# Row-maximum units dealt unevenly over the key steps of an attention stage

**Trace summary.** One profiled execution on the slowest core, in us unless ns is written; L12 is line 12 of the kernel. 1 busy time (PEld: TensorE's weight loads), 2 busy tenths in 40 slices (PEclk: granted clock), 3 DMA queues, 4 the chain that ended last, 5 costly groups with the idle time before them and its releaser, 6 DMA issues. The chain is left out here.

```text
span 4118.9 us, 62117 instructions
## 1 busy us (share of the span) xinstructions
PE 3733.3 (91%) x17724; PEld 2220.5 (54%) x17724; DVE 2366.2 (57%) x4632; ACT 1540.5 (37%) x2628; POOL 1978.2 (48%) x977
## 2 busy tenths in 40 slices
PE   6889999499699999999999999999996659999998
PEld 3677777377444444444434444444432448888887
DVE  3344534344498787777777777778851852222222
ACT  2111111122016565555656555656665111111111
POOL 1343443343216666565656666666665543333333
PEclk8899999799769999999999999999998889999999
DMA  6432231445620222211222212222001951000000
GB/s 228 130 113 70 70 108 46 147 169 196 181 61 12 58 58 61 58 39 28 60 58 58 61 23 45 60 58 58 12 9 58 317 179 42 31 31 31 31 31 31
DMA packets 178959, 320.84 MB, mean 78 GB/s; under 512 B 53795, under 2 KB 70339, under 8 KB 168775
## 3 DMA queue, kind: packets, MB, share of 16 engines
q1 hardware_dynamic: 170437, 311.39, 26.3%
q10 hardware_dynamic: 8256, 6.29, 0.6%
HBM read 219.44 MB, written 103.95 MB: 79 GB/s over the span
## 5 line engine op out<-in xcount | busy, mean ns | idle before, releaser
L1293 POOL TENSOR_TENSOR probs<-probs 128x1024 f32<-128x1024 f32 x512 | 1221.0, 2385 | 868.2 <-ACT probs L1194 868.2
L1194 ACT ACTIVATE probs<-ps 128x512 f32<-128x512 f32 x2048 | 1127.0, 598 | 768.6 <-PE ps L1115 473.2
L1231 DVE TENSOR_REDUCE mx<-ps 128x1 f32<-128x512 f32 x1344 | 886.4, 685 | 183.2 <-PE ps L1109 183.2
L1115 PE MATMUL ps<-q,k 128*128 128x512 f32 x2048 | 898.4, 444 | 39.1 <-ACT probs L1194 29.9
L1109 PE MATMUL ps<-k,q 126*128 126x512 f32 x2048 | 847.3, 427 | 52.2 <-DMA v<-v_d 32.0
L1115 PEld LDWEIGHTS ps<-q,k 128*128 128x128 f32 x2048 | 382.2, 188 | 811.3 <-ACT probs L1194 688.1
L1227 DVE CUSTOM_DVE_ANT_0 trash<-ps,wide 128x512 f32<-128x512 f32 x704 | 475.1, 687 | 157.5 <-PE ps L1109 130.1
L1125 PE MATMUL ps<-probs,v 128*32 128x512 f32 x4096 | 548.9, 608 | 7.3 <-ACT cx L1178 6.8
L1109 PEld LDWEIGHTS ps<-k,q 126*128 126x128 f32 x2048 | 403.8, 197 | 150.4 <-DVE mx L1227 47.6
L1801 POOL TENSOR_TENSOR u_lo<-u,u_hi 128x512 fp32r<-128x512 f32 x128 | 176.0, 1377 | 447.9 <-DVE u_hi L1751 447.9
L1252 DVE TENSOR_TENSOR ps<-ps,wt 128x256 f32<-128x256 f32 (+2 forms) x704 | 306.4, 439 | 138.3 <-PE ps L1115 136.8
(11 more groups left out here) (213 smaller groups left out, 4817.8 us busy)
## 6 DMA issues: line engine op xcount, KB each, us to landing
rb<-ratio_d SPq DMA_DIRECT2D x128, 128.0 KB, 4.4
q<-q_hi_d SPq DMA_DIRECT2D x32, 512.0 KB, 8.2
k<-k_hi_d SPq DMA_DIRECT2D x32, 512.0 KB, 10.7
ctx_t_d<-cx SPq DMA_DIRECT2D x128, 128.0 KB, 2.3
x<-x_d SPq DMA_DIRECT2D x16, 1024.0 KB, 5.6
xk<-in_x_t SPq DMA_DIRECT2D x8, 1024.0 KB, 11.4
xt<-in_x_chunks SPq DMA_DIRECT2D x8, 1024.0 KB, 7.9
y<-in_x_tiles SPq DMA_DIRECT2D x8, 1024.0 KB, 5.5
```

The source lines that it names most:

```text
L1115: pe.matmul(st(u, t, a), k[:, u, a, kt * P:(kt + 1) * P], q[:, u, a, qc * CH:(qc + 1) * CH], start=True, stop=True).then_inc(st_mm, 1)
L1194: act.activation(pe_ring[:, t % RING, a, :], st(u, t, a), ACT.Exp).then_inc(exp_done, 1)
L1231: dve.tensor_reduce(out, s1(u, e), AX.X, ALU.max).then_inc(unit_max, 1)
L1293: pool.tensor_tensor(pp[:, d % ADDED, :, :], pe_ring[:, 2 * d % RING, :, :], pe_ring[:, (2 * d + 1) % RING, :, :], ALU.add).then_inc(added, 1)
```

**Starting point.**

| | before |
|---|---|
| time, median of 3 (lowest to highest) | 4124.98 us (4122.06 to 4125.69) |
| profiled execution: its own time, and its span | 4120.69 us, 4118.9 us |
| busy over the span: TensorE, VectorE, ScalarE, GpSimd | 3733.3, 2366.2, 1540.5, 1978.2 us |
| within 2100 to 3100 us (attention): TensorE, VectorE, ScalarE, GpSimd | 969.13, 767.75, 608.32, 624.76 us |
| granted clock of TensorE in that stretch, share of full speed | 1.00 |
| attention's first and last band add start at | 1204.8 us, 3160.8 us |

**Reference program.**

```python
scores = jnp.einsum('bqhd,bkhd->bhqk', qh, kh) / np.float32(np.sqrt(hd))
bias = rel_table[_rel_bucket(n)]                # differs from a constant only near the diagonal
scores = scores + jnp.transpose(bias, (2, 0, 1))[None]
attn = jax.nn.softmax(scores, axis=-1)
ctxv = jnp.einsum('bhqk,bkhd->bqhd', attn, vh).reshape(Bb, n, hid)
```

**Patch.** The 128 units of a pair are dealt as a list `COUNT` over the steps: one in each of the 22 band steps, two in each of the 42 others, and the 22 that are then left over as a third unit in 22 of the 42, spread evenly. `FIRST` holds the number of a step's first unit. Steps 56 to 63 now hold 12 units instead of 16, so 12 units of pair 1 are computed ahead of pair 0. In a step with one unit it comes behind both score matmuls (and both band adds); in one with two or three the first comes between the score matmuls and the rest behind.

```diff
--- before.py
+++ after.py
@@ -962,7 +962,6 @@
         NQC = S // CH
         STEP = NQC * QB
         UNITS = 2 * QB * NCH
-        PER = UNITS // STEP
         EARLY = 8
         LOOPS = (PAIRS - 2) // SETS
         RB = 3
@@ -1032,12 +1031,20 @@
             ADDS.append(n_adds)
             n_adds += 2 if segment(t) else 0
 
+        COUNT = [1 if segment(t) else 2 for t in range(STEP)]
+        plain = [t for t in range(STEP) if not segment(t)]
+        extra = UNITS - sum(COUNT)
+        for i in range(extra):
+            COUNT[plain[i * len(plain) // extra]] += 1
+        LATE = sum(COUNT[STEP - EARLY:])
+        FIRST = [LATE + sum(COUNT[:t]) for t in range(STEP - EARLY)] + [sum(COUNT[STEP - EARLY:t]) for t in range(STEP - EARLY, STEP)]
+
         def units_of(n, u, t):
 
-            ahead, at = (1, t + EARLY) if t < STEP - EARLY else (2, t + EARLY - STEP)
+            ahead = 1 if t < STEP - EARLY else 2
             if isinstance(n, int) and n + ahead >= PAIRS:
                 return []
-            return [(n + ahead, (u + ahead) % SETS, PER * at + i) for i in range(PER)]
+            return [(n + ahead, (u + ahead) % SETS, FIRST[t] + i) for i in range(COUNT[t])]
 
         TAKE_AT = {(c + 1) * QB + 2: c for c in range(NQC - 1)}
 
@@ -1141,10 +1148,13 @@
                 pe.wait_ge(m_in, n * 128 + 128 + START)
                 for t in range(STEP):
                     units = units_of(n, u, t)
-                    for a in range(2):
-                        scores(n, u, t, a)
-                        if units:
-                            unit(*units[a])
+                    between = min(max(len(units) - 1, 0), 1)
+                    scores(n, u, t, 0)
+                    for e in units[:between]:
+                        unit(*e)
+                    scores(n, u, t, 1)
+                    for e in units[between:]:
+                        unit(*e)
                     if t == 1 and begun:
                         product(n - 1, (u - 1) % SETS, DUOS - 1)
                     if t == 2 and begun:
@@ -1159,7 +1169,7 @@
             pe.wait_ge(const_done, 9 + START)
             for e in range(UNITS):
                 unit(0, 0, e)
-            for e in range(PER * EARLY):
+            for e in range(LATE):
                 unit(1, 1, e)
             pair(0, 0)
             with pe.Fori(0, LOOPS) as i:
@@ -1255,11 +1265,15 @@
             def pair(n, u):
                 for t in range(STEP):
                     units = units_of(n, u, t)
-                    for a in range(2):
-                        if segment(t):
-                            add_band(n, u, t, a)
-                        if units:
-                            unit(*units[a])
+                    between = min(max(len(units) - 1, 0), 1)
+                    if segment(t):
+                        add_band(n, u, t, 0)
+                    for e in units[:between]:
+                        unit(*e)
+                    if segment(t):
+                        add_band(n, u, t, 1)
+                    for e in units[between:]:
+                        unit(*e)
                     if units and units[-1][2] == UNITS - 1:
                         maxima(units[-1][0])
 
```

**Outcome.** Slower: a run takes 1.6% more time than it did.

| | before | after |
|---|---|---|
| time, median (lowest to highest) | 4123.52 us (4118.21 to 4125.69) | 4187.17 us (4185.44 to 4188.36) |
| ratio, 95% interval | | 1.0156 (1.0138 to 1.0174) |
| span of the profiled execution | 4118.9 us | 4186.6 us |
| first to last band add | 1956.0 us | 2027.4 us |
| mean pair period, pairs 1 to 13 | 124.46 us | 129.09 us |

A forecast was written before the change was run, and what follows sets the result against it. The prediction took attention to be bound by TensorE wherever VectorE keeps up. Removing 3.6 of 6.7 us of stalls a pair gives 54 us, plus 2 from the prologue: 4125 - 56 = 4069 us, range 4040 to 4108.

The forecast's parts named there:

- TensorE's pace in plain steps, 1.83 us: Attention stage, plain steps: TensorE sets 1.83 us a step; the real mean is 1.94, so about 0.10 us a step are stalls.
- A band step with two units costs VectorE 2.25 us, more than TensorE's 1.83, so VectorE falls behind and stalls TensorE: Band steps before the change: VectorE's 2.25 us exceed TensorE's 1.83, score banks run out and TensorE waits for exponentials.
- With one unit a band step costs VectorE 1.56 us and TensorE about 1.60: Band steps after the change: with one unit, VectorE needs 1.56 us and TensorE about 1.60.
- 3.6 (stalls): Attention stage: of 6.7 us of stalls a pair, 3 stay and 3.6 go, 54 us in all.
- A step with three units costs VectorE 2.06 us and TensorE 2.07: balanced: Three-unit steps after the change: VectorE 2.06 us, TensorE 2.07, with a two-unit step next to it in most places.
- The rival named in the prediction: Three-unit steps with band-adding reduction stall VectorE's three unit banks 0.4 us each: 57 us slower, 4182 us; chance of slower 0.04.
- The prologue: Exposed prologue before the attention pairs: four units leave it, worth 2 or 3 us.
- The stall at the maxima: Once a pair, while VectorE finishes the maxima: 1.36 us idle, expected to stay.

**Why the prediction was wrong.**

**Outcome.** Forecast 4069 us, measured 4187 us against 4124 before. The main cause: a unit was priced at its matmul's spacing of 0.24 us wherever it stands, and it isn't worth that where the rings of three PSUM banks, one for units and one for scores, set the pace. Take the steps by twos, from one value product to the next; every other such stretch also holds a group of sums matmuls between its two steps. Plain stretches have no band step, band stretches have two. Ten units added to plain stretches without sums cost 5.34 us a pair, 0.53 each, and eight units taken from band stretches without sums returned 0.20 us, 0.03 each. Only where there are sums does a unit cost and return about 0.24 us. In all a pair of heads took 129.09 us instead of 124.46.

**TensorE's pace in plain steps, 1.83 us.** Right in the kernel before, but for a few stretches. Right also that there were stalls, about 7 us a pair (124.46 against 16 x 7.33 = 117.3).

**A band step with two units costs VectorE 2.25 us, more than TensorE's 1.83, so VectorE falls behind and stalls TensorE.** This term was mis-sized. The 2.25 adds up durations as the trace shows them, but VectorE's operations overlap: from start to start the two adds and two reductions of a traced step take 1.87 us where an add has 256 columns and 2.13 where it has 384. VectorE thus only just misses TensorE's pace, and three of the four band stretches with sums lasted 4.26 to 4.29 us before the change, like plain ones: no stall to win back. Of the 7 us of stalls about 1.6 lay at the maxima, 2.6 in steps 0 to 3 and 3 elsewhere.

**"With one unit a band step costs VectorE 1.56 us and TensorE about 1.60".** This step failed. It compared two engines' work and left out the path score, add, exponential, back to the bank, 1.85 us for three banks in the traces of both kernels. Three of the eight band stretches of a pair run at that, 3.5 to 3.6 us, with four units or with two. With only the band units left out, and nothing added anywhere, the time of a pair fell by 2.7 us, where the forecast needed 5.3 (spacings) and 3.6 (stalls), 8.9 in all. With the exponentials of six band steps cut to 64 columns those stretches came down at once, from 3.53 to 3.15 us in the mean.

**"A step with three units costs VectorE 2.06 us and TensorE 2.07: balanced".** This step failed too, and cost more. The work is balanced, but not from bank to bank. Between two products without sums TensorE issues all five units of a three-unit step and its two-unit neighbour in some 2 us and is then taken up by the product for 1 us; VectorE can't start before the first is out, and has only three banks to work from. The third units alone, with two units kept in every band step, cost 8.6 us a pair instead of 5.3. With nearly all of them put where a sums group lies between the steps, the 18 in plain stretches cost 0.234 us each and the kernel took 4142 us.

**What sets the price of five units in three banks.** Cutting the reduction of every third unit from 512 to 64 columns moved little (4182 us); cutting that of the first unit in nine stretches brought 4164 us. What counts is not how much VectorE has to do but how soon the banks that the fourth and fifth units need are free. The fourth then went without a wait, the fifth still waited, and such a stretch fell only from 3.54 to 3.41 us; both waits were not taken away together, so how much they explain in full is open.

**The rival named in the prediction**, 57 us slower because three-unit steps with the band-adding reduction stall the three unit banks, had half of the mechanism, and its size (4182 us) by luck. The stall is not 0.4 us in each of 22 steps: the 22 third units alone cost 0.39 us each with their spacing of 0.24 in it. Nor does it come from the band-adding reduction alone: plain reductions do it too (3.07 to 3.54 us for a stretch), a band-adding one makes it worse (3.67 in second place, 3.81 in first), and it shows only without sums in the stretch. And the loss has a second half that the rival did not have, the band units that returned next to nothing.

**The prologue and the stalls left.** The prologue gave 2.2 us, as forecast. The stall at the maxima did not stay but grew: its stretch went from 4.67 to 5.05 us, with one unit more. In steps 0 to 3, at the pair's boundary, 0.96 us were gained, with four units fewer in them, whose spacings alone are 0.96; the forecast had 3.6 us of stalls go away in all.

**What to carry to other kernels.**

When work is moved to balance two engines, price it on the ring between them: how long a buffer is held from the producer's start to the consumer's end, and how many the producer fills before its next pause. An engine's average load over a step says nothing about a burst of five into three buffers. And where a chain through a ring sets a stretch, taking work out of the gaps of that stretch returns nothing; see first whether a wait ends there on the ring.

Here the moved units are best put where TensorE turns to other work between the steps, the sums matmuls, and VectorE can empty the banks meanwhile; even so, 22 units moved cost more than they returned (4142 against 4118 us).

Price an engine by the distance between the starts of its operations, and do so for both engines that are compared. Here TensorE was priced so and VectorE was not, which made its band step 2.25 us long instead of 1.87 to 2.13.

**What the runs showed of the hardware.**

In this kernel a wait that ends just when TensorE would have gone on anyway still costs 0.1 us. A unit's matmul that waited for its bank started at 1871.00 us, 0.24 us after the one before it; it is shown with 0.50 instead of 0.40 us, and the next one starts 0.33 us later instead of 0.23. Its weight load is shown at 1870.99, together with it, where in the unbroken stream a load stands 0.23 us ahead of its matmul (1870.52 for the matmul at 1870.75). Between 1400 and 3000 us of the kernel after, the next start comes 0.34 us after such a late matmul, in the median, and 0.23 us after one in the stream. The Trainium skill, "TensorE: Matmul & The Clock Gate", section "Step-by-step: what each phase is for", says that one matmul's drain overlaps the next one's fill when the next is already queued, and that an isolated one can't hide it. The spacings of 0.33 and 0.23 us here agree with it in direction; whether the 0.1 us is that, or the weight load that no longer runs ahead, no run here shows.

A band-adding reduction begins 0.70 us after the start of its unit's matmul when VectorE stands idle, a plain one 0.43 us after.

The granted clock was 1.00 before and 0.99 after between 2000 and 3000 us, the 2.4 GHz level; stretches of equal content kept their length (3.50 us for the one between the products of steps 19 and 21 in every kernel that kept its exponentials whole), so the clock has no part in the result.
